# Reordered last quantisation work of a cross attention, and VectorE rounding half of the last batch of a quantised MLP

### What is the reference?

```python
# fifth: masked cross attention to ctx (16, 128, 128), 16 heads of 128, 8 key/value heads
q = (layernorm(x) @ Wq).reshape(B, T, 16, 128)...;  k, v = ctx @ Wk, ctx @ Wv   (repeated to 16 heads)
attn = softmax(where(mask, q k^T / sqrt(128), -inf));  x = x + (attn v) @ Wo

# sixth: MLP on values quantised block by block
def _mx_dequant(t):                     # blocks of 32 along the last dimension
    max_abs = jnp.max(jnp.abs(blocks), axis=-1)
    scales = jnp.maximum(max_abs / 448.0, 1e-30)
    q = (blocks / scales[..., None]).astype(jnp.float8_e4m3fn).astype(jnp.float32)
    return (q * scales[..., None]).reshape(rows, feat)
def _mx_linear(x2d, w): return _mx_dequant(x2d) @ _mx_dequant(w).T
gate, up = _mx_linear(h, gate_w), _mx_linear(h, up_w)        # 256 -> 1024
x = x + _mx_linear(jax.nn.silu(gate) * up, down_w)           # 1024 -> 256
```

### What does the change do?

In the drain of the fifth sub-layer, VectorE's scaling of weight slice 15 is moved from the end of step 7 into step 8, behind the low half of the heads of group 62. VectorE makes the rounder of the quantised h of batches 12 and 13 ahead of both. GpSimd rounds that h first and slice 15 after it. In the sixth sub-layer, the second half of the very last batch is rounded by VectorE with the same three instructions, and no longer by GpSimd; TensorE waits for it on a semaphore of its own. No arithmetic is added or removed.

```diff
 # fifth sub-layer, GpSimd
+                    if g == 0 and t == PAIRS:
+                        for part in range(3):
+                            round_h(t - 2, part)
                     if g == 0 and pair_there(t - 1):
                         round_slice(BOTH * (t - 1) + 1, 1)
...
-                    if g in (1, 2, 3) and pair_ahead(t - 2):
+                    if g in (1, 2, 3) and pair_ahead(t - 2) and t < PAIRS:
                         round_h(t - 2, g - 1)
 # fifth sub-layer, VectorE
                     if there(i):
                         row_maxima(i, g % 2)
+                    if g == 0 and t == PAIRS:
+                        exponents_h(t - 2)
+                        rounder_h(t - 2)
                     if there(i - 2):
                         make_low_heads(i - 2, g % 2)
+                    if g == 0 and t == PAIRS:
+                        scale_slice(BOTH * (t - 1) + 1, 1)
...
-                    if g == 0 and pair_ahead(t - 2):
+                    if g == 0 and pair_ahead(t - 2) and t < PAIRS:
                         exponents_h(t - 2)
-                    if g == 1 and pair_ahead(t - 2):
+                    if g == 1 and pair_ahead(t - 2) and t < PAIRS:
                         rounder_h(t - 2)
...
-                    if g in (4, 7) and pair_there(t):
+                    if g in (4, 7) and pair_there(t) and (g, t) != (7, PAIRS - 1):
                         scale_slice(BOTH * t + g // 6, g // 6)
 # sixth sub-layer, GpSimd
-                for j in range(HALVES):
+                for j in range(HALVES if b < LAST_BATCH else HALVES - 1):
                     pool.wait_ge(inner_scaled, HALVES * b + j + 1)
                     pool_round(pool, scratch[j], inner_q[s][:, j * 512:(j + 1) * 512], inner_step, inner_rounded)
 # sixth sub-layer, VectorE
+            def round_last(s):
+                step = Chain(dve, last_chain, 2)
+                step.start(0)
+                dve.wait_ge(inner_scaled, HALVES * BATCHES)
+                dve.wait_ge(innerT_filled, HALVES * (LAST_BATCH - 1))
+                pool_round(dve, scratch[1], inner_q[s][:, 512:1024], step, last_rounded)
...
                         scale_inner(i, j)
+                    if t - 1 == LAST_BATCH:
+                        round_last(1 - s)
 # sixth sub-layer, TensorE, turn_inner
-                pe.wait_ge(inner_rounded, HALVES * b + j + 1)
+                if HALVES * b + j + 1 == HALVES * BATCHES:
+                    pe.wait_ge(last_rounded, 1)
+                else:
+                    pe.wait_ge(inner_rounded, HALVES * b + j + 1)
```

More of the change, by code:

```diff
@@ L2601, in mx_mlp @@
         result_ready = sem("result_ready")
+        last_chain, last_rounded = sem("last_chain"), sem("last_rounded")
+        LAST_BATCH = BATCHES - 1
         stored = [sem(f"stored{s}") for s in range(2)]
```

### What does the profiler show before the change?

How to read it: one execution, slowest core, us unless ns; L and a number is a source line. 1 busy time by engine, 2 the same in 40 slices (tenths; PEclk the granted TensorE clock), 3 DMA queues, 4 the chain that set the end, 5 groups by cost and what they waited for, 6 DMA issues and landing times. The chain is left out here.

```text
span 1599.8 us, 30144 instructions
## 1 busy us (share of the span) xinstructions
PE 1493.5 (93%) x10240; PEld 1216.6 (76%) x10240; DVE 1034.3 (65%) x2403; ACT 962.4 (60%) x2591; POOL 724.0 (45%) x876
## 2 busy tenths in 40 slices
PE   5999889999999999899997889899999999979998
PEld 2666568888888888688874555489999999867886
DVE  4676667777777777454446777655565666668876
ACT  2766567777777777332226777577777777632221
POOL 3666535555555555222333333113344443447775
PEclk9999999999999999899999999999999999999999
DMA  6000020000000000000012000020000000000000
GB/s 240 2 2 2 1 93 5 3 5 3 5 3 4 3 3 3 22 1 1 1 37 96 1 2 1 21 82 8 8 8 8 8 5 1 1 1 14 14 14 14
DMA packets 15609, 29.82 MB, mean 19 GB/s; under 512 B 1505, under 2 KB 12002, under 8 KB 14690
## 3 DMA queue, kind: packets, MB, share of 16 engines
q1 hardware_dynamic: 15458, 27.89, 4.8%
HBM read 25.79 MB, written 2.10 MB: 17 GB/s over the span
## 5 line engine op out<-in xcount | busy, mean ns | idle before, releaser
L1387 POOL TENSOR_TENSOR weights_even<-weights_even,cross_reciprocal 128x512 f32<-128x512 f32 x64 | 66.6, 1041 | 202.4 <-DVE cross_reciprocal L1606 202.4
L921 POOL TENSOR_TENSOR weights_odd_early<-weights_odd_early,cross_reciprocal 128x512 f32<-128x512 f32 x64 | 66.7, 1042 | 197.7 <-DVE cross_reciprocal L1059 197.7
L1466 ACT ACTIVATE weights_even<-bank,cross_shift 128x128 f32<-128x128 f32 x256 | 90.7, 367 | 79.8 <-DVE cross_shift L1598 79.8
L1122 PEld LDWEIGHTS bank<-ident,weights_odd_early 128*128 128x128 f32 x768 | 94.0, 141 | 45.4 <-issue 32.9
L1122 PE MATMUL bank<-ident,weights_odd_early 128*128 128x128 f32 x768 | 115.9, 274 | 3.0 <-DVE weights_odd_early L1042 2.4
L962 ACT ACTIVATE weights_odd_early<-bank,cross_shift,cross_q_rms 128x128 f32<-128x128 f32 x256 | 113.5, 455 | 2.2 <-DVE cross_shift L1036 2.2
L1848 POOL TENSOR_TENSOR mlp_low_inner<-mlp_inner,mlp_high_inner 128x512 fp32r<-128x512 f32 x36 | 48.8, 1354 | 130.4 <-ACT mlp_high_inner L1890 130.4
L2343 DVE TENSOR_REDUCE grouped_maxima<-bank 128x4 bf16<-128x512 f32 x128 | 82.3, 684 | 34.6 <-PE bank L2425 27.0
L1596 DVE TENSOR_REDUCE cross_maxima<-bank 128x4 f32<-128x512 f32 x64 | 44.1, 690 | 84.5 <-PE bank L1726 84.5
L401 POOL TENSOR_TENSOR causal_masked_maxima<-causal_maxima,causal_constants 128x512 bf16<-128x512 bf16 x64 | 67.1, 1070 | 55.9 <-DVE causal_maxima L546 55.9
L955 ACT ACTIVATE weights_odd_early<-bank 128x512 f32<-128x512 f32 x64 | 38.3, 599 | 86.9 <-PE bank L1122 86.9
(11 more groups left out here) (349 smaller groups left out, 5292.7 us busy)
## 6 DMA issues: line engine op xcount, KB each, us to landing
weights_odd_early<-in_weights SPq DMA_DIRECT2D x2, 3072.0 KB, 15.2
weights_even<-in_weights SPq DMA_DIRECT2D x2, 2560.0 KB, 11.7
weights_even<-in_weights SPq DMA_DIRECT2D x2, 1732.0 KB, 8.8
weights_odd_late<-in_weights SPq DMA_DIRECT2D x2, 1536.0 KB, 9.5
x<-in_x SPq DMA_DIRECT2D x4, 512.0 KB, 8.0
out<-mx_result SPq DMA_DIRECT2D x16, 128.0 KB, 1.7
weights_even<-in_weights SPq DMA_DIRECT2D x2, 512.0 KB, 5.7
cross_context<-in_context SPq DMA_DIRECT2D x16, 64.0 KB, 1.8
```

What stands on the lines that cost most here:

```text
L921: pool.tensor_tensor(probs[x], probs[x], reciprocal[x][:, :].unsqueeze(2).to_broadcast([P, PER, P]), ALU.mult).then_inc(probs_divided, 1)
L1122: last = pe.transpose(bank[:, j * P:(j + 1) * P], source, core.ident[:, :])
L1387: pool.tensor_tensor(probs[x], probs[x], reciprocal[x][:, :].unsqueeze(2).to_broadcast([P, JOBS, P]), ALU.mult).then_inc(probs_divided, 1)
L1466: last = act.activation(probs[x][:, j, :], bank_scores[x][:, j * P:(j + 1) * P], ACT.Exp, scale=SCALE, bias=shift[x][:, j:j + 1], accum_ou ...
```

### What were the times without the change?

| | |
|---|---|
| measured, median of 3 runs | 1606.15 us (1600.79 to 1606.83) |
| profiled execution: time, span | 1601.65 us, 1599.8 us |
| PE / DVE / ACT / POOL busy | 93% / 65% / 60% / 45% |
| mean granted TensorE clock | 0.984 of full |
| end of GpSimd's last instruction of the fifth sub-layer | 1407.02 us |
| first instruction of the sixth sub-layer | 1407.35 us |
| DVE scaling weight slice 15 (six instructions) | 1395.39 to 1398.27 us |
| GpSimd rounding weight slice 15 (three instructions) | 1398.35 to 1401.41 us |
| ACT: last two copies of heads (groups 62, 63) end | 1397.37 and 1402.12 us |
| last result made by DVE | 1597.24 to 1597.66 us |

### Did it help?

Run time stayed within half a per cent, down by 0.36%.

The changed kernel took 1597.41 us (median of 12 runs, 1594.95 to 1600.57) against 1605.09 us (12 runs, 1600.79 to 1606.83). The recorded ratio is 0.9964 with a 95% interval of 0.9954 to 0.9973: 5.8 us saved of 1605.09, between 4.3 and 7.4. The two medians as they stand are 7.7 us apart; the text goes by the ratio.

A forecast was written before the change was run, and what follows sets the result against it. The prediction took GpSimd's late last product in the fifth sub-layer's drain and its roundings of the last half batch to set the end. It summed 1.8 + 1.6 + 0.9 = 4.3 us saved, forecasting 1601.5 us, range 1596 to 1605.5.

The forecast's parts named there:

- What bounds the drain: End of the fifth sub-layer: GpSimd's last product holds the sixth's start, having waited for VectorE's rounder behind group 63's heads.
- The size of the drain's gain: End of the fifth sub-layer: GpSimd ends between 1404.1 and 1405.8 us, the block near 1405.2 us, 1.8 us saved.
- The heads of group 63: Fifth sub-layer's drain: VectorE's last addition to x comes up to 0.8 us sooner, unless the stretched slice delays group 63.
- Rounding the last half batch on VectorE: Very end of the kernel: three VectorE products cost 2.1 us against GpSimd's 3.7 us, saving 1.6 us.
- The clock in the last batch: Last 16 products down: avoiding the clock's fall returns 2.5 us more; 0.9 us counted, as it may fall all the same.
- the start of the sixth sub-layer: Start of the sixth sub-layer: no gain counted in the sum; low clock in the weight transposes named only as a risk.
- the case for slower: Slice work beside GpSimd delays the last heads by 3 us, weight transposes meet low clock longer: 1609 us; over 0.5% slower 0.03.

### Why was the prediction right, and where a step of it missed?

**The outcome.** The forecast was 1601.5 us from a base of 1606.15 us, within 0.5%. Its terms add up to 4.3 us saved; the two times are 4.65 us apart, and nothing accounts for the 0.35 us between. Measured were 5.8 us (ratio 0.9964, 0.9954 to 0.9973), 1.5 us more than the terms, and 1597.41 us, inside the range of 1596 to 1605.5 us. The main cause is that two waits for GpSimd that set the end of their stretch were cut, 1.92 us in the drain (the end of the fifth sub-layer, from the maxima of group 63 to the first instruction of the sixth) and 1.64 us in the last half batch, 3.56 us together. A third gain followed from the first: the sixth sub-layer's weight transposes ran at full clock, which brought its first projection 0.7 to 0.86 us nearer to its start. Both waits changed by the same amounts wherever they could be seen with the rest held equal: the drain took 12.81 and 12.82 us in two kernels that have the change and 14.72 to 14.74 us in three that have neither it nor any other move of the rounder; the last batch at full clock took 15.25 us with VectorE's rounding and 16.89 us with GpSimd's, where TensorE's gap was filled with transposes that nothing reads. In the two traces of before and after alone, the last transposes began 12.31 and 10.65 us after the batch's first silu, 1.66 us apart.

**What bounds the drain: right.** The prediction had GpSimd's rounding of h holding back the next sub-layer, because VectorE made its rounder only behind the heads of group 63. In the trace of before GpSimd waited 1.83 us for it. With that single instruction moved and nothing else, the drain went from 14.73 to 13.05 us, 1.68 of the 1.92 us.

**The size of the drain's gain: 1.8 us forecast, 1.92 us measured.** GpSimd was forecast to end between 1404.1 and 1405.8 us in the time of the profile before; laid over it, it ended at 1405.08 us and VectorE at 1405.13 us, where "near 1405.2 us" had been forecast. VectorE's scaling of the last weight slice beside a busy GpSimd was put at 4 to 5 us against 2.9 us; it took 4.00 us.

**The heads of group 63: less than the bound.** They were to come up to 0.8 us sooner unless the stretched slice delayed them. ScalarE did have them 0.78 us sooner, but VectorE was still busy with the slice, and took them up only 0.24 us sooner. So the drain now ends on the attention's own path and on GpSimd at once, and the reordering beyond that one instruction brought 0.24 us.

**Rounding the last half batch on VectorE: right.** Three products at 0.68 us were to replace GpSimd's 3.7 us and save 1.6 us. They took 0.69 us each, 2.14 us in all from 1587.98 to 1590.12 us, and at equal clock the last batch became 1.64 us shorter. By the Trainium skill, "GPSIMD Engine Reference", section 3.1, an fp32 addition of two tensors, measured at 2048 columns, takes 1.96 times as long on GpSimd as on VectorE. The traces have 1.27 against 0.69 us for 512 columns, a factor of 1.84.

**The clock in the last batch: the right mechanism; its size is not one number.** The prediction counted 0.9 us for a fall of the granted clock, ahead of the last 16 products, that is shorter or avoided. It put the whole cost of the fall at 2.5 us, from 5.95 us against 3.5 us at full clock; the 16 products of the batch before took 3.62 us in the same trace, so it was 2.3 us. The profile of after has 1.06 us: from the start of the last transposes to the end of the result it took 6.26 us against 7.32 us. But the same instructions with the same idle 1.80 us stayed at full clock in the kernel with only VectorE's rounding of the last half, and took 4.57 us there, 2.75 us less than 7.32 us. Where the idle time was 3.4 us, the clock fell in all three traces that have it, and the 16 products took 5.95, 5.72 and 4.56 us; where it was 1.80 us they took 4.98 and 3.62 us. With the gap filled by transposes that nothing reads, they took 3.62 us.

**The step that missed: the start of the sixth sub-layer.** The sum had no term for it, and a lower clock in the weight transposes stood only in the case for slower. The trace of after was 0.98 us faster there, and the record splits this in two. Up to the first projection, the gain belongs to the change, as far as six traces can show it: GpSimd's late end had kept TensorE idle for 2.8 us ahead of the weight transposes. In both traces with that idle time the clock fell to half during them (5.35 us, first projection after 7.55 and 7.39 us). In the three with the shortened drain TensorE was idle for 1.11 us, and in the one with the old drain and the gap filled for 0.60 us; in all four the transposes ran at full clock (3.68 or 3.69 us, first projection after 6.69 or 6.70 us). That is a term of 0.7 to 0.86 us that the prediction put at nothing. From the first projection to the first silu, whether the clock falls differs from one execution to the next: 4.61 us before, 4.48 us after, and 3.00 to 4.61 us in the other four traces. The 0.13 us gained there are no evidence for the change, and the whole start cannot be compared: with drain and start as before it took 10.43 us in one trace and 12.16 us in another.

**What the sum leaves open.** The two waits and the weight transposes make 4.3 to 4.4 us, against 5.8 us measured (4.3 to 7.4). The shorter slow spell in the last batch adds 1.06 us in the one trace of after. Over all traces its share is not settled: from the last transposes to the end it took 5.93, 7.09 and 7.32 us with GpSimd's rounding and nothing filled in, and 4.57 and 6.26 us with VectorE's. What is known is that the kernels differ in the mean clock they were granted: the 35 timed runs of the kernel before that were taken with the experiments had a mean of 0.9802 and the 12 of the changed kernel 0.9832, and a straight line through the 35 times against their clocks gives 0.77 us for each 0.001. That is 2.3 us, with a standard error of some 0.8 us. With the 3.56 us it makes 5.9 us, near the 5.8 us of the ratio; but the mean times of these same two sets of runs are 6.6 us apart (1604.20 and 1597.62 us), so the agreement is partly luck. At the same mean clock the gain is smaller: at 0.983 three runs of before averaged 1601.10 us and four of the changed kernel 1597.83 us, 3.3 us less, and at 0.986 three averaged 1598.77 us and four 1596.09 us, 2.7 us less. How much of the clock's difference belongs to the change, through the shorter idle times of TensorE, and how much to the sitting in which the runs were made, was not separated and stays open. The two parts run alone saved 3.4 and 4.0 us (ratios 0.9979 and 0.9975), 7.4 us in sum, more than the whole; their intervals, 1.3 to 5.5 and 1.3 to 6.7 us, are too wide to speak of an interaction.

### What carries over to other kernels?

In a drain, look first for the one small instruction that the last engine waits for and that stands behind somebody else's late operand: moving it alone gave 1.68 of 1.92 us here, with the order of the rest left alone. At the very end of a kernel, where the engines no longer overlap, a helper's work belongs on the fastest idle engine, even if the split was right in the steady state. Gains of a few us are to be read in stretches between landmarks of the same trace: the times of one kernel spread over 12 us here, and an unchanged stretch of 3.0 to 4.6 us over 1.6 us. Cut the stretch finely, though: the start of the sixth sub-layer looked like mere spread as a whole, and its first half held a gain that came back in every trace with the short idle time. A shorter wait on one engine also shortens another's idle time, and that can be worth a term of its own in a sum.

### What did the runs show of the hardware?

- The same code after the same idle time of TensorE met either level of the granted clock: after 1.80 us idle it fell to half during the next transposes in one execution (products 4.98 us) and did not in another (3.62 us). After 3.4 us it fell in three of three, and the slow spell took up different shares of the products (5.95, 5.72 and 4.56 us).
- Ahead of the same 32 weight transposes, an idle time of 2.8 us was followed by a fall during them in two of two executions (5.35 us in all), and one of 1.11 us or 0.60 us by none in four of four (3.68 or 3.69 us).
- A fall can come while TensorE is already working again. In the start of the sixth sub-layer before, TensorE took up work at full clock at 1407.37 us, had a mean of 0.94 up to 1408.35 us and was at half (0.50) from then on, in the middle of a stretch in which it never paused.
- The times of one kernel stand in steps that follow its mean granted clock: of the 35 runs of before, all eight at 0.983 and 0.984 took 1600.95 to 1601.61 us, and all three at 0.986 took 1598.73 to 1598.83 us. Further down the steps touch: 1603.50 to 1605.93 us at 0.980 and 0.981, and 1605.72 to 1607.77 us at 0.976.
- VectorE's second rounder instruction on 512 columns of h took 0.41 us beside an idle GpSimd, and 1.12 and 1.15 us where GpSimd worked beside it. The one on the last half batch took 0.43 us in earlier half batches and 1.15 us in the last one, in all six traces, beside GpSimd's last product of the half ahead.
